# Attention loop of two pairs per round, and loads issued one stage earlier, in a two-layer attention and expert kernel

**Profile.** One profiled execution on the slowest core, in us unless ns is written; L12 is line 12 of the kernel. 1 busy time (PEld: TensorE's weight loads), 2 busy tenths in 40 slices (PEclk: granted clock), 3 DMA queues, 4 the chain that ended last, 5 costly groups with the idle time before them and its releaser, 6 DMA issues. The chain is left out here.

```text
span 4636.8 us, 93667 instructions
## 1 busy us (share of the span) xinstructions
PE 4213.5 (91%) x31671; PEld 1766.2 (38%) x31673; DVE 3938.9 (85%) x4489; ACT 3679.3 (79%) x4726; POOL 720.2 (16%) x727
## 2 busy tenths in 40 slices
PE   5999999999999999999999999668999999999988
PEld 2333333333333333333333333354555555555555
DVE  6999999999999999999999999836666666666677
ACT  6999999999999999999999999425444444444465
POOL 0100000000000000000000000144444444444400
PEclk7999999999999999999999999678999999999999
DMA  6201101001011011011011010410000000000000
GB/s 236 92 29 39 35 31 40 33 33 40 31 35 39 30 37 38 29 39 37 29 40 34 32 40 27 129 56 13 4 3 3 2 4 3 3 2 4 16 8 12
DMA packets 75583, 160.77 MB, mean 35 GB/s; under 512 B 14189, under 2 KB 35533, under 8 KB 68465
## 3 DMA queue, kind: packets, MB, share of 16 engines
q1 hardware_dynamic: 73366, 154.37, 10.0%
q0 software_dynamic: 2048, 4.21, 0.3%
HBM read 124.71 MB, written 38.04 MB: 35 GB/s over the span
## 5 line engine op out<-in xcount | busy, mean ns | idle before, releaser
L704 ACT ACTIVATE wave<-ps_steps 128x1024 f32<-128x1024 f32 x2560 | 2485.8, 1447 | 2.2 <-PE ps_steps L660 2.2
L740 DVE SCALAR_TENSOR_TENSOR acc<-wave,acur,acc 128x2048 f32<-128x2048 f32 x1024 | 2409.9, 2353 | 49.7 <-ACT wave L704 13.5
L660 PE MATMUL ps_steps<-mrow,kneg 52*128 52x512 bf16 x5120 | 992.4, 384 | 59.7 <-ACT wave L704 50.9
L660 PE MATMUL ps_steps<-qst,kneg 52*128 52x512 bf16 x5120 | 971.9, 376 | 0.0
L660 PE MATMUL ps_steps<-mrow,kst 52*128 52x512 bf16 x5120 | 971.9, 376 | 0.0
L660 PE MATMUL ps_steps<-qst,kst 52*128 52x512 bf16 x5120 | 971.7, 376 | 0.0
L1612 ACT ACTIVATE pr<-ps_s,nb 128x640 f32<-128x640 f32 (+7 forms) x512 | 375.6, 738 | 558.5 <-DVE nb L1664 557.4
L1646 POOL TENSOR_TENSOR pr<-pr,ri 128x640 f32<-128x640 f32 (+7 forms) x512 | 578.4, 1148 | 663.7 <-DVE ri L1669 663.0
L1664 DVE TENSOR_REDUCE nb<-ps_s 128x1 f32<-128x640 f32 (+7 forms) x512 | 363.9, 752 | 357.2 <-PE ps_s L1496 357.2
L660 PEld LDWEIGHTS ps_steps<-mrow,kneg 52*128 52x128 bf16 x5120 | 245.4, 93 | 1044.5 <-ACT wave L704 1015.6
L692 ACT ACTIVATE wt<-acc 128x2048 f32<-128x2048 f32 x257 | 601.3, 2340 | 3.2 <-DVE acc L740 3.2
(11 more groups left out here) (277 smaller groups left out, 2874.1 us busy)
## 6 DMA issues: line engine op xcount, KB each, us to landing
qst<-qs SPq DMA_DIRECT2D x128, 240.0 KB
qst<-qs SPq DMA_DIRECT2D x128, 160.0 KB
qs<-qp SPq DMA_DIRECT2D x20, 768.0 KB, 6.8
qst<-qs SPq DMA_DIRECT2D x128, 80.0 KB
w<-in_w SPq DMA_DIRECT2D x32, 256.0 KB
ks<-kp SPq DMA_DIRECT2D x4, 1536.0 KB, 10.1
kst<-ks SPq DMA_DIRECT2D x128, 48.0 KB
kneg<-ks SPq DMA_DIRECT2D x128, 48.0 KB
```

What stands on the lines that cost most here:

```text
L660: last = nc.tensor.matmul(ps[:, slot[m], a, :], k, q, start=start, stop=stop, skip_group_check=True)
L704: nc.scalar.activation(wave[:, f, qh, :, :], ps[:, slot[m], :, :], ACT.Sin, scale=TURN).then_inc(sines, 1)
L740: nc.vector.scalar_tensor_tensor(out=total, in0=wave[:, f], scalar=acur[:, w, f:f + 1], in1=total, op0=ALU.mult, op1=ALU.add).then_inc(sum ...
```

**Old kernel.**

- time, median of 3 (lowest to highest): 4636.36 us (4634.19 to 4637.3)
- profiled execution: its own time, its span: 4638.66 us, 4636.8 us
- busy share of the span: PE, DVE, ACT, POOL: 91%, 85%, 79%, 16%
- mean granted TensorE clock: 0.971

**Task.**

```python
# layer 0, attention: 16 heads of width 8
for fi, freq in enumerate(FREQS):                     # 5 frequencies
    scores = scores + a * jnp.sin(TWO_PI * sim / freq + p)
w = jax.nn.sigmoid(scores)
w = w / (jnp.sum(w, axis=-1, keepdims=True) + 1e-10)  # the denominators
out = jnp.einsum('bhij,bhjd->bhid', w, v)             # then @ Wo.T + bo, layernorm
# layer 0, experts: 16 experts, each token to its best one, 256 places per expert
buf = jnp.zeros((n_exp, cap, d), x.dtype).at[idx, safe_pos].add(...)
h = jax.nn.relu(jnp.einsum('ecd,edh->ech', buf, W1) + b1[:, None, :])
y = jnp.einsum('ech,ehd->ecd', h, W2) + b2[:, None, :]
out = y[idx, safe_pos] * gate[:, None]
# layer 1, attention: 16 causal heads of width 64; then 8 experts, the best 2 for each token
weights = jax.nn.softmax(scores, axis=-1)
```

**Change tried.**

- Attention of layer 1: every engine's loop has 4 rounds of two head pairs where it had 8 rounds of one. The steps are the same.
- Denominators: the scores stage, ahead of its last evacuation, loads those of the first three batches (96 of 128 partitions) and inverts them on VectorE; it also loads the first two chunks of numerators and the selection matrix. The mix stage loads and inverts the last batch's in a [128, 128] layout, behind the totals of its third round, and copies them to the other 32 partitions by DMA.
- Mix: routing goes in 5 parts, of 8, 8, 8, 4 and 4 tiles, and its steps are in another order.
- The rows of the first three experts are loaded at the end of the mix stage, and the results of the first two batches at the end of the experts stage.
- The buffer pr of the attention exists from the start, and the early loads go into parts of it (kp, obuf, den, rden, num, sel, yg are views of it).

The other engines' attention loops are rewritten as that of TensorE is here.

```diff
--- before.py
+++ after.py
...
+            for w in range(BODY):
+                sp.wait_ge(stored[w], 16 + 64 * (NBH // BODY - 1))
+            heads = g.NUM[1:1 + NBH].rearrange("n (h a) r q -> (n h) a r q", a=2)
+            sp.dma_start(g.den[0:EARLY_ROWS], heads[0:EARLY_ROWS, :, HD0, :]).then_inc(early_in, 16)
+            for qh in range(2):
+                for a in range(2):
+                    sp.dma_start(g.num[:, qh, a, :], g.NUM[1:1 + H0, 2 * qh + a, 0:HD0, :]).then_inc(early_in, 16)
+            sp.dma_start(g.sel, g.src["k_sel"]).then_inc(early_in, 16)
             next_head(0, NBH - BODY, H0 - BODY)
             store(0, NBH - 1)
             store(BODY - 1, NBH)
             sp.wait_ge(stored[0], 16 + 64 * (NBH // 2))
+            sp.wait_ge(early_in, 96)
...
+            first, total = g.den[0:EARLY_ROWS, 0, :], g.den[0:EARLY_ROWS, 1, :]
+            v.wait_ge(early_in, 96)
+            nc.vector.scalar_tensor_tensor(out=total, in0=first, scalar=float(L), in1=total, op0=ALU.add, op1=ALU.add).then_inc(den_steps, 1)
+            v.wait_ge(den_steps, 1)
+            nc.vector.tensor_scalar(total, total, 2e-10, None, ALU.add).then_inc(den_steps, 1)
+            v.wait_ge(den_steps, 2)
+            nc.vector.reciprocal(g.rden[0:EARLY_ROWS], total).then_inc(den_steps, 1)
             evacuate(BODY - 1, NBH, NBH // BODY)
+            v.wait_ge(den_steps, 3)
...
+    PARTS = ((0, TB), (TB, 2 * TB), (2 * TB, 3 * TB), (3 * TB, 3 * TB + 4), (3 * TB + 4, NT))
+
+    def part_of(c):
+
+        return next(p for p, (lo, hi) in enumerate(PARTS) if lo <= 4 * c < hi)
...
         def _(sp):
+            sp.dma_start(wo[:], g.src["wo0"]).then_inc(wo_in, 16)
+            sp.dma_start(bo[:], g.src["bo0"].rearrange("p (o d) -> p o d", o=1).to_broadcast([1, 4, D])).then_inc(wo_in, 16)
             heads = g.NUM[1:1 + NBH].rearrange("n (h a) r q -> (n h) a r q", a=2)
-            sp.dma_start(den[:], heads[:, :, HD0, :]).then_inc(den_in, 16)
-            for c in range(NC):
+            for a in range(2):
+                sp.dma_start(last_den[:, a, :], heads[EARLY_ROWS:, a, HD0, :].rearrange("p (j n) -> p j n", n=P)).then_inc(den_in, 16)
+            for dst, src in consts:
+                sp.dma_start(dst, src).then_inc(const_in, 16)
+            for c in range(2, NC):
                 b, qh = c // 2, c % 2
                 rows = g.NUM[1 + H0 * b:1 + H0 * (b + 1)]
-                if c >= 2:
-
-                    sp.wait_ge(tot_done, c - 1)
+                sp.wait_ge(tot_done, c - 1)
                 for a in range(2):
                     sp.dma_start(num[:, c % 2, a, :], rows[:, 2 * qh + a, 0:HD0, :]).then_inc(num_in[c % 2], 16)
-                if c == 0:
-                    for dst, src in consts:
-                        sp.dma_start(dst, src).then_inc(const_in, 16)
+                if c == 4:
+                    sp.wait_ge(den_steps, 3)
+                    sp.dma_start(rden[EARLY_ROWS:, :].rearrange("p (j n) -> p j n", n=P), last_den[:, 2, :]).then_inc(den_out, 16)
                 if c >= 2:
                     for e in range(3 * (c - 2), min(3 * (c - 1), E0)):
                         sp.dma_start(g.w1[:, e, :], g.src["w1"][e]).then_inc(w_in, 16)
@@ -807,15 +831,21 @@
             sp.dma_start(g.b1[:], g.src["b1"]).then_inc(w_in, 16)
             sp.dma_start(g.b2[:], g.src["b2"]).then_inc(w_in, 16)
             sp.wait_ge(w_in, 32 * (E0 + 1))
+            sp.wait_ge(rows_out, 16 * NT)
+            for e in range(FIRST_ROWS):
+                load_rows(sp, g, e)
...
         def _(pe):
             def share(c):
 
-                pe.wait_ge(den_inv, 1)
+                n = EARLY_ROWS
+                if c // 2 == B - 1:
+                    n = P
+                    pe.wait_ge(den_out, 16)
                 if c >= 2:
                     pe.wait_ge(aT_done, c - 1)
-                nc.tensor.matmul(psb[:, c % 2, :], sel[:, c, :], rden[:, 2, :], start=True, stop=True).then_inc(bcast, 1)
+                nc.tensor.matmul(psb[:, c % 2, :], sel[0:n, c, :], rden[0:n, :], start=True, stop=True).then_inc(bcast, 1)
...
             for k in range(NC + 2):
                 if k < NC:
                     project(k)
+                if k >= 4 and k % 2 == 0:
+                    count((k - 4) // 2)
                 if k + 1 < NC:
                     share(k + 1)
                 if k >= 2:
                     turn(k - 2)
+                if k == 2:
+                    pe.wait_ge(const_in, 16 * len(consts))
+                if k == NC + 1:
+                    count(3)
+                if k >= 2:
                     score(k - 2)
-                if k >= 4 and k % 2 == 0:
-                    count((k - 4) // 2)
-            count(B - 1)
+            count(4)
...
-                pool.wait_ge(gates, b + 1)
-                pool.wait_ge(hmod, 2 * b + 2)
-                for t in range(TB * b, TB * (b + 1)):
+            for p, (lo, hi) in enumerate(PARTS):
+                pool.wait_ge(gates, p + 1)
+                pool.wait_ge(hmod, hi // 4)
+                for t in range(lo, hi):
                     pool.indirect_dma_start(g.ROWS, bass.IndirectOffsetOnAxis(ap=g.sidx[:, t:t + 1], axis=0), hx[:, t, :],
                                             None).then_inc(rows_out, 16)
...
+            def invert_last():
+
+                v.wait_ge(den_in, 32)
+                nc.vector.scalar_tensor_tensor(out=last_den[:, 1, :], in0=last_den[:, 0, :], scalar=float(L), in1=last_den[:, 1, :],
+                                               op0=ALU.add, op1=ALU.add).then_inc(den_steps, 1)
+                v.wait_ge(den_steps, 1)
+                nc.vector.tensor_scalar(last_den[:, 1, :], last_den[:, 1, :], 2e-10, None, ALU.add).then_inc(den_steps, 1)
+                v.wait_ge(den_steps, 2)
+                nc.vector.reciprocal(last_den[:, 2, :], last_den[:, 1, :]).then_inc(den_steps, 1)
...
             total(0)
             for k in range(NC + 2):
                 if k < NC:
                     divide(k)
                 if k >= 2:
                     modulate(k - 2)
+                if k == NC + 1:
+                    pick(3)
                 if 1 <= k <= NC:
                     spread_x(k - 1)
                 if k < NC:
                     spread_o(k)
-                if k >= 4 and k % 2 == 0:
-                    pick((k - 4) // 2)
                 if 1 <= k <= NC:
                     invert(1, k - 1, xroot, xrinv, xshifted)
+                if k >= 4 and k % 2 == 0:
+                    place((k - 4) // 2)
+                if k == NC + 1:
+                    place(3)
                 if k + 1 < NC:
                     total(k + 1)
                 if k < NC:
                     invert(0, k, root, rinv, shifted)
-                if k >= 4 and k % 2 == 0:
-                    place((k - 4) // 2)
-            pick(B - 1)
-            place(B - 1)
+                if k == 2:
+                    invert_last()
+                    v.wait_ge(const_in, 16 * len(consts))
+                if k >= 3 and k % 2 == 1 and k < NC:
+                    pick((k - 3) // 2)
+            pick(4)
+            place(4)
...
+FIRST_ROWS = 3
+
+
+def load_rows(sp, g, e):
+
+    sp.dma_start(g.rows[:, e, :, :], g.ROWS[CAP * e:CAP * (e + 1)].rearrange("(k p) d -> p k d", p=P)).then_inc(g.rows_in[e], 16)
+
+
+def load_y(sp, g, b):
+
+    sp.dma_start(g.yg[:, TB * b:TB * (b + 1), :], g.OUT[L * b:L * (b + 1)].rearrange("(t p) d -> p t d", p=P)).then_inc(g.y_in[b], 16)
...
         def _(sp):
-            for e in range(E0):
-                sp.dma_start(rows[:, e, :, :], ROWS[e]).then_inc(rows_in[e], 16)
+            for e in range(FIRST_ROWS, E0):
+                load_rows(sp, g, e)
+            sp.wait_ge(y_out, 16 * NB * E0)
+            for b in range(2):
+                load_y(sp, g, b)
...
-            for b in range(B):
-                sp.dma_start(yg[:, TB * b:TB * (b + 1), :],
-                             g.OUT[L * b:L * (b + 1)].rearrange("(t p) d -> p t d", p=P)).then_inc(y_in[b], 16)
-                if b == 0:
-                    sp.dma_start(g.wqkv[:], g.src["wqkv1"][0]).then_inc(wqkv_in, 16)
+            sp.dma_start(g.wqkv[:], g.src["wqkv1"][0]).then_inc(wqkv_in, 16)
+            for b in range(2, B):
+                load_y(sp, g, b)
...
+    ROUND = 2
...
-            with pe.Fori(0, HP) as i:
-                for t in range(STEPS):
-                    scores(i, t)
-                    turn(i, t, 0)
-                    if t % 4 == 0:
-                        add_heads(i, t, t)
-                    else:
-                        next_batch(i, t)
-                    turn(i, t, 1)
-                    value(i, t)
-                    turn(i, t, 2)
-                    turn(i, t, 3)
+            with pe.Fori(0, HP // ROUND) as r:
+                for u in range(ROUND):
+                    i = r * ROUND + u
+                    for t in range(STEPS):
+                        scores(i, t)
```

(184 more changed lines are left out.)

119 lines of the change are left out of this document (35 added, 84 removed).

**Forecast.** It took attention's round borders and DMA round trips between stages as the bounds. Borders 23.0, start of mix 8.5, inversions -2.0, third part 2, rows 1 and results 2.5 made 35 us saved: 4601.4 us, range 4591 to 4616.

**After the run.** Change in run time: -0.67%.

The kernel after takes 4605.32 us in the median (4603.8 to 4605.75), the kernel before 4635.27 us on the same chips: 30 us less, a ratio of 0.9933 with a 95% interval of 0.992 to 0.9945.

A forecast was written before the change was run, and what follows sets the result against it.

The forecast's parts named there:

- The borders: Layer 1's attention: four fewer round borders at 5.76 us each save 23.0 us, if the doubled body streams as the single.
- The rival named in the prediction: Attention loop: longer wait expressions cost 256 steps some 0.2 us each, 51 us in all, for 4652 us; slower 0.04.
- The start of mix: Between scores and first division of mix: 14.7 us shrinks to an estimated 6 us with early denominators and constants, 8.5 us saved.
- the inversion ahead of the last copy: End of scores stage: the early inversion stands ahead of the last evacuation and gives back some 0.5 us.
- The stretch of mix behind that: Mix after its first division: 1.5 us given back by the last batch's inversion, 2 us won by an earlier third part.
- The inversion of the last batch's denominators: Mix, inside the busy VectorE stretch: a quarter as wide as the early inversion, it gives back 1.5 us.
- scatters without a pause: Mix: GpSimd scatters every 1.26 us unbroken to the end, so five parts help only by the third's earlier start.
- the 2 us for the earlier third part: Mix routing in five parts: gains only as much as the third part starts earlier, an estimated 2 us.
- The rows loaded ahead: From mix to experts: loading the expert rows ahead saves about 1 us.
- The results loaded ahead: From experts to merge: first results no longer wait for the next stage's start, 5.75 us behind the last scatter; saves about 2.5 us.
- The sum: Whole kernel: 23.0 + 8.5 - 2.0 + 2 + 1 + 2.5 = 35 us saved, so 4601.4 us.

**Why the prediction was right in its direction and main term, and where its smaller terms missed.**

**The main cause.** The kernel became 30 us faster, 32.8 us by the spans of the profiled executions. Of these, 22 us come from layer 1's attention: eight rounds of its loop have seven borders, the places where one round ends and the next begins, which cost 40.05 us together, and four rounds have three, which cost 17.88 us. With the loop of two pairs as the only change, the kernel took 4616.62 us against 4635.36 us. A border begins with a wait for instructions behind the jump back to the head of the loop: at all seven, a packet of 16 KB on the instruction queue q8 starts inside TensorE's idle time, and the first scores follow 2.48 to 3.05 us behind it. With a hint for that jump and eight rounds as before, five of seven borders fell from 5.7 us to 0.2-0.5 us, and the time to 4608.66 us. Of the 5.27 us that the hint took away at the first border, 3.06 us were idle time of TensorE, and 2.21 us were lost behind it, where TensorE's granted clock was 0.50 and with the hint stayed at 1.00. At the five borders that fell the packet starts while TensorE still works, at the other two inside the idle time.

**The borders, predicted 23.0 us.** The prediction multiplied one measured border (5.76 us) by four and took it that the doubled body streams as the single one does and that a remaining border keeps its cost. These steps held: inside the doubled round the next pair follows at 36.81 us without a gap, the remaining borders cost 6.08, 5.65 and 6.15 us, and the stretch became 22.05 us shorter. Borders scatter between 4.72 and 6.40 us within one execution, so one of them stood for the mean of 5.72 us by luck as much as by choice. The prediction also took a border for time in which no engine works, and that reading was wrong: TensorE stood idle for 3.16 to 3.53 us at the seven borders, and worked on at the lower clock behind that. The length of this slow stretch makes most of the scatter: from a round's first scores to those of its second step passed 6.07 us at the first border and 6.65 us at the last, but 5.41 and 5.38 us at the two that cost 4.72 and 4.95 us, against 3.86 us at the full clock. The sum did not suffer, since it used the whole distance.

**The rival named in the prediction.** Longer wait expressions in the doubled loop might have cost 0.2 us in each of its steps, a figure that no run shows, and made the kernel slower. They cost nothing: eight steps take 36.80 us before and 36.80 or 36.81 us after.

**The start of mix, predicted 8.5 us, less 0.5 us for the inversion ahead of the last copy.** The denominators of three batches were loaded and inverted one stage earlier, ahead of that stage's last copy. The first division came 9.4 us sooner behind that copy, and the copy ended 0.8 us later; 8.6 us net against 8.0. The term was right; of the 0.8 us, 0.5 us lay ahead of the inversion already, since the product that the copy waits for began at 2928.47 instead of 2927.95 us, so the inversion itself gave back some 0.3 us.

**The stretch of mix behind that, predicted 1.5 us lost and 2 us won.** Before any of this the head start of 8.60 us had shrunk to 8.17 us at the first statistics of VectorE (2949.29 to 2941.12 us): TensorE waited 0.37 us for the bias, which was still loaded in this stage. The inversion of the last batch's denominators took 1.45 us on a VectorE without idle time, as foreseen. After it the first part's scatters began 7.25 us earlier than before (2985.13 to 2977.88 us), 1.35 us of the head start lost. The second part's began only 5.21 us earlier (3002.85 to 2997.64 us): in the new order VectorE stood idle for 0.53 us for the scores and for 1.66 us for a root of ScalarE (and for 0.78 us for such a root ahead of the first part's scatters), where it had no idle time in the kernel before. The third part's began 6.51 us earlier (3019.86 to 3013.35 us), so placing it ahead of the totals won back 1.3 us and not the net 2 us of the sum. GpSimd then scattered at 1.26 us each up to the end, so cutting the last part in two brought nothing. The prediction spoke of scatters without a pause; in the kernel before that held only from the third part on, with pauses of 7.46 and 6.45 us ahead of it. In all 2.16 us were lost where 0.5 us of gain were in the sum. The step that failed is the 2 us for the earlier third part: it took VectorE to be busy throughout in the new order as in the old one.

**The rows loaded ahead, predicted 1 us.** From the last scatter to the first transpose of rows passed 8.83 us before and 5.43 us after: 3.4 us won, so the size was wrong by a factor of more than three. The experts' results then left 1 us sooner behind that transpose, but not by the loads: TensorE's granted clock rose from 0.50 to 1.00 some 7 us behind the first transpose in the kernel before (at 3054.8 us) and some 4 us behind it in the kernel after (at 3042.4 us), and the third expert's transposes began 8.16 and 7.18 us behind the first. Why the clock rose sooner stays open. The load no longer waits for the end of the stage on all engines, and lands while they pass from one stage to the next (timelines of PE, before and after):

```profile
3047.94 0.69 PE L1117 MATMUL ps_t<-ident,rows 128*128 128x128 f32 x2 [20.26 <-DMA rows<-rowsd]
```

```profile
3038.10 0.66 PE L1180 MATMUL ps_t<-ident,rows 128*128 128x128 f32 x2 [17.28 <-PEq L774]
```

Before, TensorE waited for the rows; after, it was released by its own stage entry (PEq).

**The results loaded ahead, predicted 2.5 us.** They were worth nothing to the total. VectorE did begin the merge with the stage's entry, 0.05 us behind GpSimd's first fill, where it had begun 4.4 us behind it (3129.30 against 3124.88 us). But its next small TENSOR_SCALAR then met a fill of 6.93 us on GpSimd that had started before it, and took 5.54 us in place of 1.17. It ended with that fill, 11.29 us behind the stage's first fill in both kernels, so VectorE's earlier start was lost whole. The merge took 41.76 us, as before (41.75). With the fills in pieces of 512 columns it took 36.29 us, and the one execution of that kernel 4599.66 us. The prediction counted the wait that an earlier load removes, and did not ask what the work that starts earlier would run into. That the fill held it up is shown by the two ends (3125.34 and 3125.36 us, 0.02 us apart) and by the 0.35 us that the TENSOR_SCALAR took beside the short fills; what the two engines share there is not shown.

**The sum.** 35 us predicted, 30 us measured (32.8 us by the spans). The border term and the start of mix carried it. Two misses of opposite sign hid each other by luck: 3.4 us instead of 1 us for the rows, nothing instead of 2.5 us for the results. Inside mix 2.7 us less than foreseen were won. The sum had no term for TensorE's clock, which gave 1 us in the experts stage; at the start of layer 1's attention 0.83 us were lost, and there the clock was 0.50 up to 3158 us, over 2 us behind the first scaled scores, against under 1 us in the kernel before. The last 0.78 us, behind the attention, have no cause found. The spans differ by more than the medians mostly because the profiled execution of the kernel before (4638.66 us) lay above its median of 4635.27 us.

**What to carry to other kernels.**

Read the price of a loop's jump back from the distance of the same step across it and within it, and not from the idle time alone, since here 2.21 of 5.27 us came behind the idle time, at a granted TensorE clock of 0.50. Where the body is long, as here (32 steps in some 147 us), try fewer and longer rounds, on every engine at once: two pairs a round took four of seven borders away and 22.0 us of the span, and on TensorE alone 8.2 us. When a load is moved ahead, look at what else runs at the time to which the released work moves: a long fill on GpSimd beside small TENSOR_SCALARs on VectorE swallowed the whole 4.4 us here (a TENSOR_SCALAR took 5.54 us in place of 1.17 beside a fill of 6.93 us), and cutting it into short pieces gave 5.5 us back.

**What the runs showed of the hardware that was not expected.**

- TensorE and VectorE each wait at their own jump back, at the same time. With TensorE's jump taken away at four of seven borders these cost 2.25 to 3.55 us instead of 5.7, with VectorE idle for 2.78 to 3.13 us, a little under TensorE's 3.16 to 3.53 us. ScalarE's and GpSimd's own waits are not shown.
- An idle time of 3.53 us on TensorE at a border was followed by a granted clock of 0.50 for some 4 us, which cost another 2.21 us; with 0.47 us of idle time the clock stayed at 1.00.
- A hint for the jump back took away five of seven borders and left two at their full 5.66 us; executions of that kernel spread from 4600.77 to 4613.39 us, those of the kernel with two pairs a round from 4614.9 to 4617.94 us. At the five an instruction packet on q8 started 2.69 to 3.01 us ahead of the round's first scores, with TensorE still at work, and at the two inside its idle time. What decides which of the two happens was not tried.
- A TENSOR_SCALAR of 8 columns on VectorE took 5.54 us beside a fill on GpSimd and 0.17 us beside none (at 3138.58 us in the same execution). Beside fills in pieces of 512 columns it took 0.35 us. The scalar_tensor_tensor, tensor_tensor, statistics and aggregate instructions ahead of it ran beside the same fills at their usual length (8 scalar_tensor_tensors in 2.19 us, and 2.18 us beside none).
